# Cosine attention computed transposed, by pairs of heads, in one unrolled pipeline without barriers

### What is the reference?

```python
...
    x = x + _L1_attn_ref(_layernorm(x, axis=-1), L1_attn_w_q, L1_attn_w_kv, L1_attn_w_out, L1_attn_b_out, L1_attn_scale)
...
    def _L1_attn_ref(x, w_q, w_kv, w_out, b_out, scale):
...
        b, s, _ = x.shape
        h = scale.shape[1]
        q = (x @ w_q).reshape(b, s, h, -1).transpose(0, 2, 1, 3)
        kv = x @ w_kv
        k, v = jnp.split(kv, 2, axis=-1)
        k = k.reshape(b, s, h, -1).transpose(0, 2, 1, 3)
        v = v.reshape(b, s, h, -1).transpose(0, 2, 1, 3)
        q = _l2norm(q) * jnp.exp(scale)
        k = _l2norm(k)
        sim = jnp.einsum('bhid,bhjd->bhij', q, k)
        attn = jax.nn.softmax(sim, axis=-1)
        out = jnp.einsum('bhij,bhjd->bhid', attn, v)
        out = out.transpose(0, 2, 1, 3).reshape(b, s, h * out.shape[-1])
        return out @ w_out + b_out
```

### Which lines change?

The stage is rewritten. It is one unrolled sequence of 64 pairs of heads (8 groups of 8 pairs, 512 tokens each), and on each engine the phases of pairs n to n - 4 alternate in a fixed order, with semaphores that only count up and one barrier at the end. q and k are projected with their features on partitions, both heads of a pair in one matmul. The sums of squares come from four matmuls against a constant, one for each quarter of the partitions; ScalarE takes the inverse root, and four transfers from SBUF to SBUF spread it over the partitions. Scores run as two heads on the two halves of TensorE's rows, values and denominators as two heads on the two halves of its columns. GpSimd adds the exponentials of the two key tiles before the denominator's matmul. VectorE divides pairs straight into the layout that the output projection takes. Cut to its core (what is taken out is in the listing above):

```diff
+    N = GROUPS * PAIRS
+    OUTS = 11
+    S_BANK, O_BANK, DEN_BANK, A_BANK, X_BANK = 0, 4, 5, 6, 7
+    FIRST, LAST = -PAIRS, N + 7
+    group_of, pair_of = (lambda n: n // PAIRS), (lambda n: n % PAIRS)
...
+        xn, xnT = sb("xn", [P, GT, D]), sb("xnT", [P, 2, GN])
+        qk, sq = sb("qk", [P, 3, 2, GN]), sb("sq", [P, 2, GN])
+        ss, inv, inv_all = sb("ss", [P, 2, SEQ]), sb("inv", [P, 2, SEQ]), sb("inv_all", [P, 2, 2, GN])
+        v = sb("v", [P, 2, GT, INNER])
+        probs, summed = sb("probs", [P, 2, GB, 2, ST, SEQ]), sb("summed", [P, 2, GB, 2, SEQ])
+        rden, oT = sb("rden", [P, GN]), sb("oT", [P, OUTS, GN])
...
+                def send_inverse(n):
+                    sp.wait_ge(inverted, n + 1)
+                    if n >= 2:
+                        sp.wait_ge(unit, 2 * n - 2)
+                    for c in range(4):
+                        rows_c = inv[32 * c:32 * c + 32, n % 2, :]
+                        source = bass.AP(rows_c.tensor, rows_c.offset, [rows_c.ap[0], [0, 4], rows_c.ap[-1]])
+                        sp.dma_start(inv_all[:, n % 2, c // 2, of_seq(c % 2)], source).then_inc(inv_sent[n % 2], 16)
+
+                for i in range(FIRST, LAST + 1):
+                    if (n := within(i - 1)) is not None:
+                        send_inverse(n)
...
+                def project(n, m):
+                    g = group_of(n)
+                    if m == 0:
+                        if n == 0:
+                            pe.wait_ge(w["loaded"], w["total"])
+                        if pair_of(n) == 0:
+                            pe.wait_ge(xn_ready, g + 1)
+                        if n:
+                            pe.wait_ge(copied, 2 * n)
+                    else:
+                        pe.wait_ge(v_copied, n + 1)
+                    c = m * INNER + pair_of(n) * P
+                    pe.matmul(banks[:, A_BANK, :], w["Wqkv"][:, c:c + P], xnT[:, g % 2, :], start=True, stop=True).then_inc(qk_projected, 1)
+
+                def project_v(n):
+                    pe.wait_ge(copied, 2 * n + 1)
+                    g, t, half = group_of(n), pair_of(n) % GT, pair_of(n) // GT
+                    c = 2 * INNER + half * HALF
+                    pe.matmul(banks[:, A_BANK, :], xnT[:, g % 2, t * P:(t + 1) * P], w["Wqkv"][:, c:c + HALF],
+                              start=True, stop=True).then_inc(v_projected, 1)
+
+                def norm(n):
+                    pe.wait_ge(squared, 2 * n + 2)
+                    take_x(clamped, n + 1)
+                    for c in range(4):
+                        last = pe.matmul(banks[32 * c:32 * c + 32, X_BANK, 0:SEQ], consts["heads_of_pair"], sq[:, c // 2, of_seq(c % 2)],
+                                         start=True, stop=True)
+                    last.then_inc(norm_summed, 1)
+                def score(n, s):
+                    pe.wait_ge(unit, 2 * n + 2)
+                    if n:
+                        pe.wait_ge(exped, 4 * (n - 1) + 2 * s + 2)
+                    q, k = (qk[:, n % 3, m, :] for m in range(2))
+                    for tile in range(ST):
+                        at = s * SEQ + tile * P
+                        for r in range(2):
+                            rows_r = slice(r * HD, (r + 1) * HD)
+                            last = pe.matmul(banks[:, S_BANK + 2 * s + r, tile * SEQ:(tile + 1) * SEQ], k[rows_r, at:at + P],
+                                             q[rows_r, of_seq(s)], start=True, stop=True)
+                    last.then_inc(scored, 1)
+
+                def values(n, s):
+                    g, j = group_of(n), pair_of(n)
+                    pe.wait_ge(exped, 4 * n + 2 * s + 2)
+                    pe.wait_ge(probs_summed, 2 * n + s + 1)
+                    pe.wait_ge(v_copied, PAIRS * g + j // GT * GT + 2 * s + 2)
+                    if s == 0 and n:
+                        pe.wait_ge(normalized, n)
+                    for tile in range(ST):
+                        for r in range(2):
+                            rows_r, c = slice(r * HD, (r + 1) * HD), (2 * j + r) * HD
+                            pe.matmul(banks[rows_r, O_BANK, of_seq(s)], v[:, g % 2, s * ST + tile, c:c + HD], probs[:, n % 2, s, r, tile, :],
+                                      start=(tile == 0), stop=(tile == ST - 1))
+                    for r in range(2):
+                        rows_r = slice(r * HD, (r + 1) * HD)
+                        last = pe.matmul(banks[rows_r, DEN_BANK, of_seq(s)], consts["ones"][:, 0:HD], summed[:, n % 2, s, r, :],
+                                         start=True, stop=True)
+                    last.then_inc(valued, 1)
...
+                for i in range(FIRST, LAST + 1):
+                    if within(i) is not None:
+                        project(i, 0)
+                    if (n := within(i - 1)) is not None:
+                        norm(n)
+                    if within(i) is not None:
+                        project_v(i)
+                    if (n := within(i - 2)) is not None:
+                        score(n, 0)
+                    if within(i) is not None:
+                        project(i, 1)
+                    if (n := within(i - 2)) is not None:
+                        score(n, 1)
+                    if (n := within(i - 3)) is not None:
+                        values(n, 0)
+                        values(n, 1)
+                    if (g := group_at(i, 2 - PAIRS)) is not None:
+                        turn_x(g)
+                    if (tile := tile_at(i)) is not None:
+                        project_out(tile)
...
+                def invert_norm(n):
+                    act.wait_ge(clamped, n + 1)
+                    act.activation(ss[:, n % 2, :], ss[:, n % 2, :], ACT.Ln).then_inc(logged, 1)
+                    act.wait_ge(logged, n + 1)
+                    if n >= 2:
+                        act.wait_ge(inv_sent[n % 2], 64 * (n // 2))
+                    if n == 0:
+                        act.wait_ge(up_ready, 1)
+                    act.activation(inv[:, n % 2, :], ss[:, n % 2, :], ACT.Exp, bias=up[:], scale=-0.5).then_inc(inverted, 1)
...
+                def invert_den(n):
+                    act.wait_ge(valued, 2 * n + 2)
+                    if n:
+                        act.wait_ge(normalized, n)
+                    act.activation(rden[:], banks[:, DEN_BANK, :], ACT.Ln).then_inc(den_logged, 1)
+                    act.wait_ge(den_logged, n + 1)
+                    act.activation(rden[:], rden[:], ACT.Exp, scale=-1.0).then_inc(rden_ready, 1)
...
+                    if within(i) is not None:
+                        square(i, 0)
+                    if (n := within(i - 1)) is not None:
+                        invert_norm(n)
+                    if within(i) is not None:
+                        copy_v(i)
+                    if (n := within(i - 2)) is not None:
+                        exp(n, 0)
+                    if within(i) is not None:
+                        square(i, 1)
+                    if (n := within(i - 2)) is not None:
+                        exp(n, 1)
+                    if (n := within(i - 3)) is not None:
+                        invert_den(n)
+                    if (g := group_at(i, 2 - PAIRS)) is not None:
+                        copy_x(g)
...
+                def take(n, m):
+                    dve.wait_ge(qk_projected, 2 * n + m + 1)
+                    if n >= 3:
+                        dve.wait_ge(scored, 2 * (n - 3) + 2)
+                    dve.tensor_copy(qk[:, n % 3, m, :], banks[:, A_BANK, :]).then_inc(copied, 1)
+
+                def clamp(n):
+                    dve.wait_ge(norm_summed, n + 1)
+                    if n >= 2:
+                        dve.wait_ge(inverted, n - 1)
+                    dve.tensor_scalar(ss[:, n % 2, :], banks[:, X_BANK, 0:SEQ], 1e-24, UP, ALU.max, ALU.mult).then_inc(clamped, 1)
+
+                def unite(n):
+                    dve.wait_ge(inv_sent[n % 2], 64 * (n // 2 + 1))
+                    dve.wait_ge(squared, 2 * n + 2)
+                    for m in range(2):
+                        a = qk[:, n % 3, m, :]
+                        dve.tensor_tensor(a, a, inv_all[:, n % 2, m, :], ALU.mult).then_inc(unit, 1)
+
+                def normalize(n):
+                    dve.wait_ge(rden_ready, n + 1)
+                    if n >= OUTS:
+                        dve.wait_ge(out_ready, GT * (group_of(n - OUTS) + 1))
+                    dve.tensor_tensor(oT[:, n % OUTS, :], banks[:, O_BANK, :], rden[:], ALU.mult).then_inc(normalized, 1)
...
+                    if (g := group_at(i, -PAIRS)) is not None:
+                        measure(g)
+                    if (g := group_at(i, 1 - PAIRS)) is not None:
+                        normalize_x(g)
+                    if (n := within(i - 4)) is not None:
+                        normalize(n)
+                    if within(i) is not None:
+                        take(i, 0)
+                    if (n := within(i - 1)) is not None:
```

(171 more changed lines are left out.)

87 lines of the change are left out of this document (removed).

### What did one profiled run look like?

How to read it: one execution, slowest core, us unless ns; L and a number is a source line. 1 busy time by engine, 2 the same in 40 slices (tenths; PEclk the granted TensorE clock), 3 DMA queues, 4 the chain that set the end, 5 groups by cost and what they waited for, 6 DMA issues and landing times. The chain is left out here.

```text
span 7291.5 us, 130088 instructions
## 1 busy us (share of the span) xinstructions
PE 6447.3 (88%) x51713; PEld 3888.3 (53%) x51713; DVE 4398.8 (60%) x7622; ACT 3585.7 (49%) x5896; POOL 2013.4 (28%) x1333
## 2 busy tenths in 40 slices
PE   7999978999986666689965899999999999999998
PEld 4666656676773222256643455555555555555554
DVE  3444433222304888833344788888888888888885
ACT  3434424454522334334433466665666666666664
POOL 0000000000001334300000455555555555555553
PEclk9999978898956778789976899999999999999999
DMA  1000000000000000000000111111111111111111
GB/s 49 1 1 1 1 0 1 1 1 1 1 24 5 0 0 0 0 1 0 0 1 20 30 33 42 39 33 40 38 33 42 39 33 42 39 33 45 38 38 27
DMA packets 146538, 141.31 MB, mean 19 GB/s; under 512 B 19781, under 2 KB 137062, under 8 KB 145766
## 3 DMA queue, kind: packets, MB, share of 16 engines
q1 hardware_dynamic: 145990, 133.59, 7.7%
HBM read 30.77 MB, written 2.10 MB: 5 GB/s over the span
## 5 line engine op out<-in xcount | busy, mean ns | idle before, releaser
L2191 POOL TENSOR_TENSOR local_ssum<-local_sq 128x512 f32<-128x512 f32 x384 | 692.5, 1803 | 2296.8 <-ACT local_sq L1979 2296.2
L2199 POOL TENSOR_TENSOR local_rot<-local_rot,local_inv_all 128x512 f32<-128x512 f32 x768 | 961.6, 1284 | 90.7 <-DMA local_inv_all<-local_inv 89.9
L1800 PE MATMUL banks<-local_y,local_Wqkv 128*128 128x512 f32 x1536 | 823.7, 618 | 63.8 <-ACT local_sq L1979 61.0
L2001 ACT ACTIVATE local_probs<-local_probs,local_npeak 128x1152 f32<-128x1152 f32 x384 | 482.7, 1257 | 355.2 <-DVE local_probs L2105 355.2
L2105 DVE TENSOR_TENSOR local_probs<-banks,band 128x576 f32<-128x576 f32 x768 | 546.3, 753 | 183.4 <-PE banks L1835 178.1
L2085 DVE TENSOR_TENSOR local_rot<-banks,local_rotary_scaled 128x512 f32<-128x512 f32 x768 | 526.0, 685 | 192.8 <-PE banks L1800 187.1
L823 POOL PARTITION_ALL_REDUCE int_allmax<-int_rowmax x1 | 0.4, 378 | 2187.0 <-issue 2187.0
L1979 ACT ACTIVATE local_sq<-banks 128x512 f32<-128x512 f32 x768 | 459.6, 598 | 244.2 <-DVE local_sin L2086 237.8
L1835 PEld LDWEIGHTS banks<-local_rot 32*128 32x128 f32 x12288 | 415.1, 185 | 224.8 <-issue 202.8
L2092 DVE TENSOR_TENSOR local_rot<-local_rot,local_sin 128x1024 f32<-128x1024 f32 x384 | 501.8, 1307 | 40.4 <-DVE local_sin L2086 0.5
L986 PE MATMUL banks<-mamba_seen,ident 128*128 128x512 f32 x512 | 325.6, 769 | 223.3 <-POOL mamba_seen L1060 223.2
(11 more groups left out here) (401 smaller groups left out, 11981.1 us busy)
## 6 DMA issues: line engine op xcount, KB each, us to landing
local_inv_all<-local_inv SPq DMA_DIRECT2D x768, 128.0 KB, 2.7
local_Wqkv<-in_L_ffn_Wqkv_quads SPq DMA_DIRECT2D x36, 256.0 KB, 3.0
local_Wo<-in_L_ffn_Wo_quads SPq DMA_DIRECT2D x6, 512.0 KB, 3.5
experts_w_W<-in_L_ffn_W SPq DMA_DIRECT2D x1, 2048.0 KB
out<-x SPq DMA_DIRECT2D x8, 256.0 KB, 2.3
local_W<-in_L_ffn_W SPq DMA_DIRECT2D x12, 170.5 KB, 2.3
cosine_w_Wqkv<-in_L_attn_w_kv SPq DMA_DIRECT2D x1, 1024.0 KB
mamba_drive<-in_pick SPq DMA_DIRECT2D x1, 768.0 KB, 5.2
```

The costliest lines, as they stand in the source:

```text
L1800: pe.matmul(seqs(banks[:, QK_BANK, :]), Wqkv[:, at:at + P], y_group(g), start=True, stop=True).then_inc(qk_projected, 1)
L2001: act.activation(a, a, ACT.Exp, bias=npeak[:, layer:layer + 1], scale=SCALE).then_inc(exped, 1)
L2191: pool.tensor_tensor(ssum[:, n % 2, m, :], sq[:, 0, :], sq[:, 1, :], ALU.add).then_inc(square_summed, 1)
L2199: pool.tensor_tensor(a, a, twice(inv_all[:, n % 2, m, of_seq(s)]), ALU.mult).then_inc(united, 1)
```

### What were the times without the change?

| what | value |
| --- | --- |
| time, median of 3 runs | 7300.73 us (7299.51 to 7301.55) |
| the profiled execution: its own time, its span | 7293.42 us, 7291.5 us |
| busy share of the span: TensorE, its weight loads, VectorE, ScalarE, GpSimd | 88%, 53%, 60%, 49%, 28% |
| mean granted clock of TensorE, of full speed | 0.913 |
| cosine stage: its first VectorE operation (L585) to the next stage's first (L101) | 1141.3 to 2191.3 us |

### What did the forecast say?

It took a loop through VectorE and the transfers as the bound: 64 x 9.0 = 576 us, LayerNorms and output adds 27, filling and draining 35, about 638 us for the stage, a gain near 410; 6,890 us, between 6,800 and 6,990.

### Did it help?

Change in run time: -4.0%.

The kernel takes 7009.42 us (median of 4 runs, 7004.13 to 7013.0), against 7301.14 us of the kernel before beside it: ratio 0.960, interval 0.9583 to 0.9616. The forecast was 6,890 us with a range up to 6,990, so the direction came and about 119 us of the gain did not.

What follows compares the result with a forecast made beforehand.

Steps and rivals of the forecast that it cites:

- So the limit moves: Cosine attention: TensorE would cost some 5 us a pair of heads against 16.4 us, and no longer be the limit.
- the same list: TensorE's matmuls for one pair of heads and 512 tokens, priced at 0.54 us per 512 columns: some 5 us.
- VectorE's loop: Cosine attention: VectorE's ordered work, with ScalarE's inverse norms and the transfers, takes 9.0 us a pair, 576 us for 64.
- The transfers: Four issued transfers after the inverse of the norms, 4.67 us of the 9.0 us per pair.
- the two multiplications by the inverse norms: VectorE's two unites in each pair, 1.22 us of the 9.0 us.
- fit beside it: GpSimd's two sums per pair, about 1.3 us each, run beside VectorE's 9.0 us without adding to it.
- filling and draining: Start and end of the cosine stage, some 35 us of the 638 us.
- The pairing: Half-height and half-width matmuls overlap in pairs on TensorE, assumed in its some 5 us a pair.
- The strongest way to slower: Halves don't overlap and clock falls to half: over 16.5 us TensorE a pair, near 7,320 us; slower at all 0.03.
- The clock rose instead of falling: Forecast: the clock may fall when TensorE idles half the time, lengthening steps; a little allowed in the range.

### Why the direction was right and the size wrong

**The main cause of the gain, and of its limit, is TensorE's work.** The stage fell from 1,050 to 754 us because TensorE got less to do and did it at a higher clock: 960 busy us became 652. Transposes of q, k and the result (148 us busy) are gone, the scores went from 312 to 150 us, values with denominators from 274 to 213; the sums of squares added 41. It fell no further because the chain through TensorE still sets most steps: 63 steps took 679 us (first clamp at 1161.45, last at 1840.22), 10.8 us each, with TensorE busy 617 us of them. (VectorE's clamp of the sums of squares stands once in each step, so its starts count the steps.)

**The step that failed: "At 0.54 us for 512 columns, one pair of heads for 512 tokens then costs TensorE some 5 us ... So the limit moves."** The 0.54 us were the busy time of one record. A float32 matmul leaves two records here: 384 records for 8 groups x 24 projections. The profile gives a hint too, as a group's count can be held against the loops in the code. At 1.08 us the same list gives some 10 us a pair (617 us over 63 steps, 9.8 us, is what was measured), which is more than the 9.0 us that were forecast for VectorE's loop, the supposed new limit. So the limit did not move. With TensorE's work cut to about 0.6, by fewer columns and fewer matmuls and the other engines' work kept, the kernel took 66 us less. With the score matmuls put on the same rows, 1.72 us more of it in each step, the steps at full clock grew by 1.72 us and the kernel by 120 us; in its profiled execution, 18 us longer than the median, 39 us of the excess lie in six steps where the granted clock was 0.62. With GpSimd's addition of the exponentials undone and twice as many denominator matmuls in its place, 0.87 us more a step, the kernel took 42 us more. The Trainium skill, page "FP8 and Floating Point Precision", section "TensorE Precision Notes", says that true FP32 takes four passes through the array. This trace shows two records a matmul and about 2.0 ns a column (1.05 us from start to start for 512); how many passes that is, it does not show.

**The forecast's limit, a loop of 9.0 us through VectorE, ScalarE and the four transfers that spread the inverse norms, was nearly right as a loop but did not set most steps.** The transfers were forecast at 4.67 us and took 4.55. Left out, they gave 21 us, and the steps of 9.73 us, or 11.28 with an output projection, stayed. With TensorE's work cut to about 0.6 and GpSimd's sum left out, the steps at a granted clock of 1.00 took 9.05 us on average, so the loop shows where the others step back. One term of it was too small: the two multiplications by the inverse norms, forecast at 1.22 us, took 1.29 us alone and up to 2.4 us while GpSimd added. With GpSimd's sum left out they fell to 1.29 us again and the kernel gained only 11 us, inside the uncertainty, since VectorE then waited as much longer, for the denominator (1.07 us in a step of 9.73) or for the output projection. That GpSimd's sums "fit beside it" was wrong as a statement on VectorE, and cost little. The Trainium skill, page "SBUF — State Buffer", section "Who interferes with whom", says that a VectorE instruction with two SBUF inputs contends with a GpSimd instruction that reads SBUF, over a shared port pair that is an exclusive lock. The trace agrees: where both began within 0.04 us, the two multiplications took 2.37 us instead of 1.29, and the sum 1.79 us instead of 1.27.

**Where the 116 us of the stage went.** Forecast 638 us: 603 for steps with LayerNorms and output adds, 35 for filling and draining. Measured 754: 679 and 75. So 76 us are the longer steps, which TensorE's doubled cost sets but for some 15 us (with GpSimd's sum or with the transfers left out, the 63 steps took 664 us), and 40 us are the ends: 16.6 us until the first clamp, and 58.7 us from the last clamp to the next stage's LayerNorm, of which 24 us (1875 to 1899) are the next stage's loads and preparation, which the 1,050 us before held as well and the forecast did not set aside. With TensorE's work cut to about 0.6 and GpSimd's sum left out, the 63 steps took 605.6 us, about what the forecast had; part of that agreement is chance, as the clock was lower there (0.84).

**The pairing worked as forecast.** Four score matmuls that took 1.99 us on the same rows took 1.13 us on both halves, and undoing that alone gave back 120 of the 292 us gained, part of it through the clock. The strongest way to slower, no overlap and half the clock, did not come.

**The clock rose instead of falling.** Three windows of the kernel before, columns length, busy PE, PEld, DVE, ACT, POOL, clock:

```profile
1786.00:1801.00 15.00, 13.95 (x41) 10.41 (x42) 0.61 (x2) 3.51 (x6) 0.00 (x0) 0.50 0.00 0
...
1816.00:1900.00 84.00, 79.06 (x460) 60.06 (x459) 28.87 (x65) 46.07 (x84) 0.00 (x0) 0.99 0.00 1
...
2065.00:2165.00 100.00, 98.59 (x370) 83.63 (x370) 6.68 (x22) 21.77 (x34) 0.00 (x0) 0.52 0.00 0
```

and the same eight score records of that kernel, in the low stretch and behind it:

```profile
1787.05 3.75 PE L644 MATMUL banks<-cosine_turned_qk 64*128 64x256 f32 x8 [1.45 <-ACT cosine_probs L720]
...
1804.87 1.99 PE L644 MATMUL banks<-cosine_turned_qk 64*128 64x256 f32 x8
```

Before the change the granted clock fell to 0.50 (1.2 GHz) when a new group began, where TensorE had waited at the barrier (14.0 us in six waits over the stage), and stood near it through the whole last group, though TensorE counted as busy 98.6 of 100 us. After the change it was 0.97 to 1.00 in each window of 60 us from 1200 to 1860. A mean of 0.85 over 1,024 us and 0.97 over 730.5 us mean some 307 and 44 us at 1.2 GHz; if TensorE was the limit all that time, half of it was lost, 154 and 22 us. So by this estimate up to 130 of the 296 us came from the clock. No run separates it from the work that was saved, and none shows alone what dropping the transposes or the barriers gave.

Left open: whether moving the division behind the copy of q in VectorE's order would shorten the 9.73 us steps was not tried.

### What carries over to other kernels?

Divide a group's busy time by the matmuls that the code issues, not by the records of the profile, before a new matmul is priced from it; a factor of two there decides which engine is named the limit. Where two loops end in the same moment, the trace can't tell which holds the step: take each away alone and see whether the step's length moves. A saving on an engine off the chain turns into a wait of the same length.

### What did the runs show of the hardware?

- Two float32 matmuls on the two halves of TensorE's rows overlap to 1.13 us for four of 256 columns, against 1.99 us on the same half: a factor of 1.76.
- VectorE's two multiplications of SBUF tiles, 1.29 us alone, took up to 2.41 us beside a GpSimd addition of 1.27 us.
- In the kernel before, the clock stayed at 0.50 to 0.52 for the whole last group, with TensorE counted as busy 123.6 of 125 us. Score matmuls of 256 columns, value matmuls of 65, transposes and, at the end, the output projection filled it.
- With TensorE's work cut to about 0.6, the granted clock was 0.81 to 0.86 in windows of 100 us, and TensorE was busy 496 us of 666 instead of 652 of 730.5. The same matmuls of a step counted as 5.31 us busy at a clock of 1.00 and as 8.19 us at 0.65.
